# Moving the issue of the row writes from SyncE to ScalarE in a relational graph network

## What was changed

The function that issues the row writes moves from SyncE's program to ScalarE's. In the loop the write follows the copy of the sums, while the rows that it writes were scaled before that copy. Outside the loop it follows the scaling directly. SyncE's program keeps the loads in their order.

```diff
 @block.sync
-            def write_rows(layer, i, half, par, u):
-                sp.wait_ge(g_kept, step(layer, i, u) + 1)
-                sp.dma_start(fetched_rows[bass.ds(i, 1), :, 4 * u:4 * u + 4, :].rearrange("o p k d -> p (o k) d"),
-                             g_out[u % 4][:, :, :]).then_inc(g_written[u % 4], 16)
...
-                    rows = kept(layer, i, half, par, u)
-                    if rows:
-                        write_rows(*rows)
                     if u + 3 < STEPS:
                         load_tiles(layer, i, half, par, u + 3)
...
-                    write_rows(*rows)
                     if rows[1] == 1 and rows[4] == 1:
...
-                if layer < GATED:
-                    write_rows(*late_fetch(layer))
 @block.scalar
+            def write_rows(layer, i, half, par, u):
+                act.wait_ge(g_kept, step(layer, i, u) + 1)
+                act.dma_start(fetched_rows[bass.ds(i, 1), :, 4 * u:4 * u + 4, :].rearrange("o p k d -> p (o k) d"),
+                              g_out[u % 4][:, :, :]).then_inc(g_written[u % 4], 16)
...
                     keep_sums(layer, i, u)
+                    if rows:
+                        write_rows(*rows)
                     if fin:
                         fin_end(layer, blk, old, stage, own)
...
                 for rows in first_fetches(layer, LEAD - 1):
                     keep_gather(*rows)
+                    write_rows(*rows)
...
                 if layer < 2:
                     keep_gather(*late_fetch(layer))
+                    write_rows(*late_fetch(layer))
...
                         if layer == 2 and j == 0 and stage == 1:
                             keep_gather(*late_fetch(layer))
+                            write_rows(*late_fetch(layer))
```

## The computation

```python
def _rgcn_layer(h, W, src, dst, rel, norm, activation):
    t = jnp.einsum('nd,rdo->rno', h, W)
    msg = t[rel, src] * norm
    agg = jax.ops.segment_sum(msg, dst, num_segments=N_NODES)
    ...
# x = layernorm(x + three of these layers(x)); then
h_all = jnp.einsum('ni,rio->rno', x, weight)
gate_all = x @ gate_weight.T
score = jax.nn.sigmoid(gate_all[src, rel] + gate_bias[rel, 0])
msg = score[:, None] * h_all[rel, src]
h = jax.nn.relu(jax.ops.segment_sum(msg, dst, num_segments=n_nodes) + bias)
x = layernorm(x + h)
```

## The kernel as it stood

| | before |
|---|---|
| median of 3 runs | 4934.73 us (4933.25 to 4939.31) |
| the profiled execution's own time | 4935.65 us |
| its span | 4933.7 us |
| TensorE matmul busy | 4134.2 us (84%) |
| GpSimd busy | 2841.7 us (58%) |
| VectorE busy | 3180.4 us (64%) |
| ScalarE busy | 2311.0 us (47%) |
| transfers of SyncE's queue (q1) | 707.96 MB, 44.7% of 16 engines |
| transfers of ScalarE's queue (q10) | 99.56 MB, 6.0% |
| indirect transfers (q0) | 178.43 MB, 16.2% |

### Profiler output for the unedited kernel

The page is one execution under the profiler, slowest core; times in us unless marked ns, Lnnn a source line. Parts: engine busy times, 40 slices in busy tenths (PEclk is TensorE's granted clock), DMA queues, the critical chain, the costliest instruction groups (busy, mean ns, idle before and its releaser), DMA issues.

```text
span 4933.7 us, 117683 instructions
## 1 busy us (share of the span) xinstructions
PE 4134.2 (84%) x32743; PEld 3653.5 (74%) x32743; DVE 3180.4 (64%) x8555; ACT 2311.0 (47%) x7472; POOL 2841.7 (58%) x2761
## 2 busy tenths in 40 slices
PE   3566555589999998999999989988889878888887
PEld 2333333389888897888988978888888868888886
DVE  7999999955555554555555545655556646667674
ACT  1111111155555554455555545766667654444442
POOL 0000000067777775777777757776667647777775
PEclk8666667699999999999999999999999979999997
DMA  2111111188888887888888878877778858888885
GB/s 60 41 38 45 44 37 40 30 253 265 263 263 265 256 269 211 241 268 259 260 264 262 272 208 243 249 233 228 233 228 241 229 168 243 246 236 246 239 252 129
DMA packets 698811, 993.83 MB, mean 201 GB/s; under 512 B 137689, under 2 KB 463608, under 8 KB 698136
## 3 DMA queue, kind: packets, MB, share of 16 engines
q1 hardware_dynamic: 568056, 707.96, 44.7%
q0 software_dynamic: 87104, 178.43, 16.2%
q10 hardware_dynamic: 42976, 99.56, 6.0%
HBM read 596.92 MB, written 385.44 MB: 199 GB/s over the span
## 4 chain that ended last, share of the span: by engine, by line
PE 55%; POOL 10%; DVE 10%; issue 10%; ACT 6%; DMA 5%; ACTq 1%; DVEq 1%; SPq 0%; POOLq 0%
PE banks L1644 14%; PE banks L1623 14%; POOL gathered L686 10%; PE banks L1654 8%; PE banks L1667 8%; PE banks L1447 8%; DMA gathered<-table,rows_now 3%; DVE prod L1056 2%; DVE spill_key L1102 2%; ACT g_out L921 1%; PE banks L1566 1%; PE banks L1535 1%; DVE ko L1047 1%; ACT rows_out L806 1%; DVE cell_rhs L1071 1%
## 5 line engine op out<-in xcount | busy, mean ns | idle before, releaser
L686 POOL DMA_INDIRECT gathered<-table,rows_now x2720 | 2813.3, 1034 | 1253.2 <-issue 941.5
L1644 PE MATMUL banks<-code_hot,tiles 128*128 128x128 f32 x8704 | 1233.6, 286 | 20.0 <-DMA tiles<-fetched_rows 17.9
L1644 PEld LDWEIGHTS banks<-code_hot,tiles 128*128 128x128 f32 x8704 | 1081.4, 195 | 22.8 <-DMA tiles<-fetched_rows 19.0
L929 ACT ACTIVATE acc_sb<-banks 128x256 f32<-128x256 f32 x1088 | 417.8, 384 | 1285.6 <-PE banks L1644 1272.7
L921 ACT ACTIVATE g_out<-banks,scales 128x128 f32<-128x128 f32 x3264 | 930.1, 375 | 189.8 <-ACT rows_out L811 68.6
L1667 PE MATMUL banks<-spill_hot,gathered 128*128 128x64 f32 x5440 | 768.3, 270 | 76.2 <-DMA gathered<-table,rows_now 70.8
L1294 DVE TENSOR_TENSOR sums<-sums,banks 128x16 f32 x2176 | 371.4, 171 | 691.1 <-PE banks L1654 465.4
L1667 PEld LDWEIGHTS banks<-spill_hot,gathered 128*128 128x128 f32 x5440 | 727.2, 196 | 113.0 <-DMA gathered<-table,rows_now 84.5
L1235 DVE TENSOR_TENSOR code_hot<-iota,codes 128x512 f32<-128x512 f32 x1088 | 746.0, 686 | 4.4 <-PE banks L1644 3.3
L1654 PE MATMUL banks<-acc_sb,wbuf 128*128 128x128 f32 x3944 | 532.8, 289 | 150.2 <-ACT acc_sb L929 83.1
L1654 PEld LDWEIGHTS banks<-acc_sb,wbuf 128*128 128x128 f32 x3944 | 480.8, 198 | 229.1 <-issue 130.7
(11 more groups left out here) (162 smaller groups left out, 3186.9 us busy)
## 6 DMA issues: line engine op xcount, KB each, us to landing
fetched_rows<-g_out SPq DMA_DIRECT2D x1088, 256.0 KB
tiles<-fetched_rows SPq DMA_DIRECT2D x1088, 256.0 KB
src_line<-cell_src SPq DMA_DIRECT2D x272, 392.0 KB
table<-rows_out ACTq DMA_DIRECT2D x192, 392.0 KB
gathered<-table,rows_now POOLq DMA_INDIRECT x2720
table<-rows_out ACTq DMA_DIRECT2D x64, 245.0 KB
res<-in_x SPq DMA_DIRECT2D x126, 49.0 KB
h_odd<-hrow ACTq DMA_DIRECT2D x64, 49.0 KB
```

The costliest lines, as they stand in the source:

```text
L686: nc.gpsimd.indirect_dma_start(gathered[:, s, :], None, tables[layer % 2][0:NPAD * R0, :], bass.IndirectOffsetOnAxis(ap=rows_now[now][:, k ...
L929: nc.scalar.activation(acc_sb[u // 4 % 2][:, :, u % 4 * 2:u % 4 * 2 + 2, :].rearrange("p r g w -> p g r w"), acc[:, 0:2 * CODES].rearrange ...
L1644: last = nc.tensor.matmul(acc[:, at:at + CODES], tiles[:, u % TILES, a, :], code_hot[u % 2][:, a, :], start=(a % 2 == 0), stop=(a % 2 == 1))
```

## Expected

TensorE and GpSimd were taken to share the bound in the four layers. Terms -10 + 8 + 8, about +6 us, gave 4940 us, 8 times in 10 within 4912 to 4972 us.

## On the chip

The edit cost 1.3% of the run time.

| | before | after |
|---|---|---|
| median of 4 runs each | 4933.99 us (4925.96 to 4939.31) | 4999.43 us (4981.27 to 5012.40) |
| ratio to before, 95% interval | | 1.0131 [1.0096, 1.0166] |
| the profiled execution: its time, its span | 4935.65, 4933.7 us | 5001.29, 4999.2 us |
| ScalarE busy | 2311.0 us | 2368.0 us |
| transfers of SyncE's queue (q1), of ScalarE's (q10) | 707.96, 99.56 MB | 422.68, 384.84 MB |

What follows compares the result with a forecast made beforehand.

Steps and rivals of the forecast that it cites:

- that term: Third layer's loop: under 0.1 us of each issue shows, some 272 issues, a third reaching TensorE, about 8 us added.
- only the third layer pays: In the four layers' loops: ScalarE's slack hides the added issues except in the third layer, where ScalarE is crowded.
- The prediction's own way to the slower side: Third layer's issues not hidden, 272 x 0.35 us, half on the path, plus 16 us at layers' starts: about 4995 us; slower 0.33.
- loads that no longer stand behind the writes: SyncE's loads, freed from its 1999.3 us of waiting, give back perhaps 10 of TensorE's 17.9 us waiting for tiles.
- The issues outside the loops: 38 issues directly following their scaled rows: 38 x 0.41 is 16 us, half counted, 8 us added.
- a second bound: In the layers GpSimd shares the bound with TensorE: 533.90 of 700 us busy in the first, almost no rest between gathers.

## Looking back

### Why the prediction was wrong

The prediction was 4940 us; the kernel took 4999 us.

**The main cause** is the time that the issue takes of ScalarE in the third layer. With that layer's writes given back to SyncE the kernel fell from 4999 to 4950 us; with ScalarE writing in that layer alone it rose from 4935 to 4984 us. Both give 49 us, of a loss of 65 us. An extra transfer of 8 KB, issued by ScalarE at the same place in the kernel before, made the layer 42.8 us longer without the writes' traffic: most of it is the issue, not the bytes.

**The step that failed** was the size of that term. The prediction counted under 0.1 us of each issue as visible and a third of the third layer's 272 issues as reaching TensorE, 8 us in all. It had seen an issue of 0.88 us lie under running copies in that layer, and took it that issues are hidden. There, by the program, four scaling copies stand ahead of the issue, over a microsecond of work for it to lie under. In the change only one copy of 0.38 us, that of the sums, stands ahead, and the next copy starts only when the issue is done: in one such step 0.70 us after the copy of the sums began, instead of 0.29. Over the layer's 272 steps the delay is 0.29 us on average, not under 0.1, 78 us in all, and TensorE's idle time rose by 24.9 us, about a third of that. So the share that reaches TensorE was judged rightly, and the exposure of each issue about three times too small. That only the third layer pays was right too: the delay is as long in the fourth, 0.30 us, which grew by 3.0 us. Why the third has no room for it was argued, not tested: its normalisation goes through ScalarE in turns with TensorE and VectorE, and the profile before already showed ScalarE busy at 484.94 of 700 us there, against 348.05 of 740 us in the fourth layer. As a whole the term came out about six times too small (49 against 8 us), for half of those 49 us came by a way that it didn't hold, the clock. The prediction's own way to the slower side, issues exposed in the third layer, has the right place, and its 4995 us (its terms add up to 4998) come near the measured 4999. That is partly luck: half of 272 x 0.35 us is 48 us, all by way of idle time, where 25 us of idle time were measured.

**The second part of the loss was left out:** TensorE's clock. TensorE was busy 25.0 us longer in that layer for the same matmuls, as it spent 94.4 instead of 40.8 us at 1.2 GHz. It also falls at the stops at the loops' ends. At the eight branches back of the first two layers, the 16 matmuls that follow the stop took 2.05 us, all at 2.4 GHz, five times before and never after; at the first of them, after 4.46 us of idle, they took 3.77 us (before, after 2.13 us, 3.28 us). An extra issue of 283 ns in the third layer brought no more of the low clock than before (40.5 us), one of 339 ns some (63.4 us). The real writes brought 71.9 us with SyncE made to wait for the rows as before, and 102.7 us with SyncE free and ScalarE writing in that layer alone. So the length of the issue seems to be a part of it, and SyncE's freedom another; these are single executions, which differ by some 16 us without any such change, and no run settles the shares. What brings the clock down so often in this layer stays open.

**SyncE's waiting cost something, as the prediction said, and was worth something that it did not see.** It expected to gain about 10 us from loads that no longer stand behind the writes. The gain is real: no wait of TensorE for tiles is left, and the steps of the first, second and fourth layers, loop ends apart, are together 24.8 us shorter. But SyncE's stops at the loops' ends had kept the transfer engines clearer while code was read. Released, it filled the 8 us behind VectorE's branches back with 2.44 MB instead of 1.83 on average, VectorE's way back took 6.24 us instead of 3.72, and the 20 steps in which a pass of a loop begins 45.6 us more. When SyncE was made to wait for the rows again, with ScalarE still writing, these steps fell from 224.0 to 189.4 us, against 178.4 before, with 1.85 MB in those 8 us. Making it wait also took back most of the gain, so it is worth nothing in the total: with the third layer's writes given back, SyncE made to wait or not made 4946 or 4950 us, no difference that the intervals show.

**The issues outside the loops**, at the starts of the layers, were put at 8 us. From the first scaled rows to the first copy of sums in the first layer it is 35.3 us instead of 32.5, so about 3 us there; the stretches between the layers moved by less than 5 us either way, with no clear sign.

**GpSimd**, which the prediction held for a second bound, did not matter: its issue time between gathers stayed (933.3 against 941.5 us), while it waited for TensorE 243.5 us instead of 152.7.

With both causes undone at once, the third layer's writes given back and SyncE made to wait in the other three, the kernel took 4946 us; what remains is 0.28%, 14 us. Of the 6.4 us that the profiled span shows of it, 5.4 us lie before the first copy of sums; 2.2 of these are there before the first rows are scaled, so ahead of the change's own work. The rest was not traced further.

### What to carry to other kernels

Before an issue is moved to a computing engine, look at what stands directly ahead of it and behind it in that engine's program, stage by stage: here it was hidden under work handed over earlier, and delayed the instruction behind it by what was left. An engine that was busy for 70% of a stage and took turns with others had no slack to lend there, though its share of the whole span was under half.

A queue engine that stands waiting may be what keeps the transfers thin at a moment when something else needs them, such as reads of code at a loop's end. Look at those moments before taking the wait away.

Where a change costs far more in one stage than in the others, it can be undone there alone: with the third layer's writes put back, the loss fell from 1.3% to 0.3%. Nothing was gained over the kernel before in any run.

### What the runs showed of the hardware

A branch back at a loop's end took TensorE 4.61 us and VectorE 3.72 us on average in this kernel (VectorE's in the first three layers; in the fourth, 0.2 to 0.3 us). Its length went with what the transfer engines carried: with 1.83, 2.44 and, SyncE made to wait again, 1.85 MB in the 8 us behind VectorE's branch, VectorE's mean was 3.72, 6.24 and 3.52 us, and TensorE's 4.61, 6.32 and 5.11 us.

Of the three transfers tried, an issue's duration on ScalarE went with the partitions and hardly with the bytes: 283 ns in the median for 4 KB from 8 partitions, 339 ns for 8 KB from 128, and 343 ns for 256 KB from 128 (338 to 383 ns over the five runs in which ScalarE writes). A few lasted over 1.2 us. The Trainium skill, "DMA: Bandwidth & Descriptors", section "Rules for kernel authors", says that spreading transfers over issuing engines saves only issue time, since all run on the same transfer engines. The runs agree in that the issue time moved with the issue; here it went from an engine that was waiting anyway (SyncE, 1999.3 us for ScalarE's rows) to one on the path.
